# First stage of an AdaLN and feed-forward layer in Strassen's scheme, with x copied to the output by DMA

## What was changed

Batch 0 stays as it is in its products, but q_emb and the modulation run up to two chunks ahead of them, and its rows are added to the output like the others. From batch 1 on, two tiles of 128 rows are a pair; there are 14 pairs of 7 products, each product 12 matmuls of 512 columns over half of the inner dimension. The weight combinations T1, T3, T4 and T2 (`combo_...`) are made once, during batch 0; the combinations of x (`sum_s1` to `sum_s4`) are made for each pair, one pair ahead, in a ring of eight parts. The bias enters PSUM by matmuls of their own (`bias`): one each ahead of products 0 and 2 of every pair, and eight in batch 0. The products are put together in SBUF by copies of ScalarE and additions of VectorE. The modulation moves to ScalarE (`x_mods`). The copy of x to the output is a DMA from DRAM to DRAM (`copy_x`), and GpSimd adds y onto it by a DMA that accumulates. The picks are found in two passes, of six and two batches, in place of four of two. The loops of the first stage are unrolled. The rest of the diff is places in SBUF, semaphore counts and the order of the loads.

```diff
+        def quarter(Q, side, half):
+
+            b, p = Q // 2 + 1, Q % 2
+            home = x_groups[GROUP_HOME[b][half]].rearrange("p (k n) -> p k n", k=4)
+            j = 2 * p + side
+            return home[:, :, j * P:(j + 1) * P]
+
+        def part_source(Q, i):
+
+            return (s1, quarter(Q, 1, 0), quarter(Q, 0, 0), quarter(Q, 0, 1), quarter(Q, 1, 1), s4, s1)[i]
+
+        def part_slot(n):
+            return parts[:, (n + 6) % SLOTS]
...
+            def copy_x(b, half):
+
+                at = bass.ds(b * SEQ + half * (SEQ // 2), SEQ // 2)
+                sp.dma_start(out[at, :], x_rows[at, :]).then_inc(d_x[b % 4], 16)
...
                 pe.wait_ge(d_cond, 16)
                 q_emb(0)
+                q_emb(1)
                 for kc in range(KC):
-                    if kc < KC - 1:
-                        q_emb(kc + 1)
                     pe.wait_ge(x_lo, kc + 1)
                     pe.wait_ge(w_lo, kc + 1)
-                    for j in range(TT - 1):
-                        last = y_chunk(0, kc, j, 2 * j)
+                    if kc == KC - 1:
+                        pe.wait_ge(bias_ok, 2)
+                    for s in range(3):
+                        y_chunk(kc, FIRST_ORDER[s], 2 * s)
                         if kc == KC - 1:
-                            last.then_inc(y_mm, 1)
+                            bias(2 * s, 0, False, True)
+                            bias(2 * s + 1, 2, False, True).then_inc(y_mm, 1)
+                    for mo in (2 * kc + 2, 2 * kc + 3):
+                        if mo < KC:
+                            q_emb(mo)
...
+            def product(Pn, i):
+
+                c = 3 * (Pn % 2)
+                b = (c, c + 1, c + 2, 6, c + 1, c, c + 2)[i]
...
+                if i == 3:
+                    if Pn == 0:
+                        pe.wait_ge(y_relu, TT)
+                    else:
+                        pe.wait_ge(y_copy, 3 * (Pn - 1) + 2)
+                if i == 4:
+                    pe.wait_ge(y_part, 4 * Pn + 1)
+                if i == 6:
+                    pe.wait_ge(y_part, 4 * Pn + 2)
+                if i == 0:
+                    bias(b, 1, True, False)
+                if i == 2:
+                    bias(b, 0, True, False)
+                part = part_slot(PRODUCTS * Pn + i)
+                wt = PRODUCT_W[i]
+                for k in range(4):
+                    last = three(bank(b), (part[:, k, 0, :], part[:, k, 1, :]), (wt[:, k, 0, :], wt[:, k, 1, :]),
+                                 k == 0 and i in (1, 3), k == 3)
+                last.then_inc(x_used, 1)
...
+            def x_mods(b, kcs):
...
-                    act.wait_ge(x_mod, c + 1)
-                    after(act, y_mm, gemm_done)
-                    nc.scalar.activation(xx[:, p, kc, 0, :], xT[:, kc % 4, :], ACT.Copy).then_inc(x_hi, 1)
...
+            def part_hi(Q, i):
+
+                n = PRODUCTS * Q + i
+                act.wait_ge(x_mod, KC * (Q // 2 + 2))
+                if i in (0, 1, 5, 6):
+                    act.wait_ge(x_mix, 4 * Q + {0: 1, 1: 2, 6: 3, 5: 4}[i])
+                if n < SLOTS:
+                    act.wait_ge(y_mm, n // 2 + 1)
+                else:
+                    act.wait_ge(x_used, n - SLOTS + 1)
+                nc.scalar.activation(part_slot(n)[:, :, 0, :], part_source(Q, i), ACT.Copy).then_inc(x_hi, 1)
...
+            def copy_c(Pn):
+                act.wait_ge(x_used, PRODUCTS * Pn + 2)
+                s = 4 + 2 * Pn
+                act.wait_ge(y_score, s - 2)
+                for u in (s, s + 1):
+                    act.wait_ge(d_y[u % 4], 16 * (u // 4))
+                    act.wait_ge(d_out[u % 4], 16 * (u // 4))
+                nc.scalar.activation(z_tile(s + 1)[:, 512:D], bank(3 * (Pn % 2)), ACT.Copy).then_inc(y_copy, 1)
+
+            def copy_a(Pn):
+                act.wait_ge(x_used, PRODUCTS * Pn + 4)
+                nc.scalar.activation(z_tile(4 + 2 * Pn)[:, 0:512], bank(6), ACT.Copy).then_inc(y_copy, 1)
+
+            def copy_b(Pn):
+                act.wait_ge(x_used, PRODUCTS * Pn + 7)
+                b = 3 * (Pn % 2) + 2
+                nc.scalar.activation(z_pairs[Pn % 2][:, 512:1536].rearrange("p (x n) -> p x n", x=2),
+                                     psum[:, b:b + 1, :].broadcast_to([P, 2, 512]), ACT.Copy).then_inc(y_copy, 1)
+
+            def y_out(Pn):
+                for side in range(2):
+                    s = 4 + 2 * Pn + side
+                    act.wait_ge(y_part, 4 * Pn + 3 + side)
+                    if side == 0:
+                        act.wait_ge(y_part, 4 * Pn + 3)
+                    nc.scalar.activation(z_tile(s), z_tile(s), ACT.Relu).then_inc(y_relu, 1)
+                for side in range(2):
+                    y_store(4 + 2 * Pn + side)
...
+            for Pn in range(PAIRS):
+                b = Pn // 2 + 1
+                for i in range(PRODUCTS):
+                    if i == 0 and Pn > 0:
+                        copy_b(Pn - 1)
+                    if i == 0 and Pn % 2 == 1 and b + 1 < BATCH:
+                        x_mods(b + 1, range(4, KC))
+                    if Pn < PAIRS - 1:
+                        part_hi(Pn + 1, i)
+                    if i == 1 and Pn > 0:
+                        y_out(Pn - 1)
+                    if i == 2:
+                        copy_c(Pn)
+                    if i == 4:
+                        copy_a(Pn)
...
-            def x_plus_y(b, j):
-                t = b * TT + j
-                pool.wait_ge(y_relu, t + 1)
-                pool.wait_ge(d_x[j], 16 * b + 16)
-                nc.gpsimd.tensor_tensor(xrow[:, j, :], xrow[:, j, :], y[:, j % 2, :], ALU.add).then_inc(out_row, 1)
+            def x_plus_y(s):
+
+                b, j = tile_of(s)
+                pool.wait_ge(y_relu, s + 1)
+                pool.wait_ge(d_x[b % 4], 32 * (b // 4) + 32)
+                pool.dma_start(out[bass.ds((b * TT + j) * P, P), :], z_tile(s), accum_op=ALU.add).then_inc(d_out[s % 4], 16)
...
+            def sum_s1(Q):
+                dve.wait_ge(x_mod, KC * (Q // 2 + 2))
+                after(dve, x_lo, KC + PRODUCTS * Q)
+                nc.vector.tensor_tensor(s1, quarter(Q, 1, 0), quarter(Q, 1, 1), ALU.add).then_inc(x_mix, 1)
+
...
+            def part_lo(Q, i):
+                n = PRODUCTS * Q + i
+                dve.wait_ge(x_hi, KC + n + 1)
+                part = part_slot(n)
+                nc.vector.tensor_tensor(part[:, :, 1, :], part_source(Q, i), as_f32(part[:, :, 0, :]),
+                                        ALU.subtract).then_inc(x_lo, 1)
+
+            def y_v(Pn):
+
+                dve.wait_ge(y_copy, 3 * Pn + 1)
+                z = z_tile(5 + 2 * Pn)[:, 512:D]
+                nc.vector.tensor_tensor(z, z, bank(3 * (Pn % 2) + 1), ALU.add).then_inc(y_part, 1)
+
+            def y_11(Pn):
+
+                dve.wait_ge(y_copy, 3 * Pn + 2)
+                z = z_tile(4 + 2 * Pn)[:, 0:512]
+                nc.vector.tensor_tensor(z, z, bank(3 * (Pn % 2) + 2), ALU.add).then_inc(y_part, 1)
+
+            def y_rest(Pn):
+
+                dve.wait_ge(y_copy, 3 * Pn + 3)
+                c = 3 * (Pn % 2)
+                z = z_pairs[Pn % 2][:, 512:1536]
+                nc.vector.tensor_tensor(z, z, pair(c), ALU.add).then_inc(y_part, 1)
+                dve.wait_ge(y_part, 4 * Pn + 1)
+                z = z_tile(5 + 2 * Pn)[:, 512:D]
+                nc.vector.tensor_tensor(z, z, bank(c + 2), ALU.add).then_inc(y_part, 1)
+
+            def score(s):
+                b, j = tile_of(s)
+                dve.wait_ge(y_relu, s + 1)
+                after(dve, y_score, s)
+                if s >= 2 * PAIRS:
+                    dve.wait_ge(h_sel, min(s - 2 * PAIRS + 1, 3))
+                nc.vector.scalar_tensor_tensor(junk[:, 0:D], z_tile(s), 1.0, wr_row, ALU.mult, ALU.mult,
...
             for kc in range(KC):
                 modulation(kc)
-                x_chunks(0, 0, (kc,))
-            dve.wait_ge(d_bias, 16)
+                x_first(kc)
+                if kc == 3:
+                    combo_sum(0)
+                if kc == 4:
+                    combo_sum(1)
+                if kc == 5:
+                    combo_lo(0)
+                    bias_own()
+                if kc == 6:
+                    combo_lo(1)
+            bias_rest()
+            combo_sum(2)
+            combo_sum(3)
+            combo_lo(2)
+            combo_sum(4)
+            combo_lo(3)
+            combo_sum(5)
+            x_means(1, 0)
+            combo_lo(4)
+            combo_lo(5)
+            combo_sum(6)
+            combo_sum(7)
+            x_means(1, 1)
             dve.wait_ge(d_wr, 16)
...
+            sum_s1(0)
+            part_lo(0, 0)
+            sum_s3(0)
+            part_lo(0, 1)
+            sum_s2(0)
+            part_lo(0, 2)
+            sum_s4(0)
+            part_lo(0, 3)
+            part_lo(0, 4)
+            part_lo(0, 5)
+            combo_lo(6)
+            combo_lo(7)
+            part_lo(0, 6)
```

(248 more changed lines are left out.)

642 lines of the change are left out of this document (374 added, 268 removed).

## The computation

```python
def cond(v, q, W3, b3, W2, b2):           # v: x, 8 x 512 x 1024; q: 8 x 512
    q_emb = relu(q @ W3 + b3)
    x = (n * v + v_sum) * q_emb[:, None, :]   # n = 512, v_sum: sum of v over the rows
    return relu(x @ W2 + b2)              # W2: 1024 x 1024

def ffn(hidden, ...):                     # hidden = y = cond(...)
    scores = hidden @ w_router            # the 64 best rows of each batch are picked, 512 in all
    # attention with rotary angles over the picked rows, then a gated feed-forward of 4096
    # output = hidden, with the picked rows replaced by gate * processed + (1 - gate) * picked

out = x + ffn(cond(x, cond_1024, ...), ...)
```

## The kernel as it stood

| what | value |
|---|---|
| time, median of 3 runs | 1269.29 us (1268.15 to 1269.94) |
| time of the profiled execution | 1268.64 us |
| its span in the profile | 1266.4 us |
| TensorE busy | 1234.0 us (97%) |
| VectorE busy | 886.0 us (70%) |
| ScalarE busy | 506.7 us (40%) |
| GpSimd busy | 462.5 us (37%) |
| HBM read, written | 126.08 MB, 37.75 MB |
| mean granted clock of TensorE | 0.997 |

### One profiled run, no edit

One profiled execution on the slowest core, in us unless ns is written; L12 is line 12 of the kernel. 1 busy time (PEld: TensorE's weight loads), 2 busy tenths in 40 slices (PEclk: granted clock), 3 DMA queues, 4 the chain that ended last, 5 costly groups with the idle time before them and its releaser, 6 DMA issues.

```text
span 1266.4 us, 18880 instructions
## 1 busy us (share of the span) xinstructions
PE 1234.0 (97%) x6960; PEld 1075.5 (85%) x6960; DVE 886.0 (70%) x1117; ACT 506.7 (40%) x823; POOL 462.5 (37%) x202
## 2 busy tenths in 40 slices
PE   7989999999999999999989999999999999999998
PEld 6868888888887888888868879999999999888886
DVE  3686775867768477777784569999888888544443
ACT  3443333242233144544453245555455555422220
POOL 3333333233348243343444443232222222544442
PEclk9999999999999999999999999999999999999999
DMA  8576455565644111111113243315232240342231
GB/s 283 187 236 217 165 199 199 178 209 198 233 174 167 54 54 64 50 50 66 50 50 117 100 166 134 134 67 200 76 126 113 89 152 16 109 159 97 99 99 66
DMA packets 50127, 164.72 MB, mean 130 GB/s; under 512 B 5392, under 2 KB 5520, under 8 KB 50064
## 3 DMA queue, kind: packets, MB, share of 16 engines
q1 hardware_dynamic: 41856, 133.96, 30.8%
q10 hardware_dynamic: 5712, 20.97, 4.2%
q0 software_dynamic: 2496, 8.91, 2.1%
HBM read 126.08 MB, written 37.75 MB: 129 GB/s over the span
## 4 chain that ended last, share of the span: by engine, by line
PE 84%; DVE 10%; issue 3%; ACT 2%; DMA 0%; ACTq 0%; SPq 0%; DVEq 0%; POOLq 0%; POOL 0%
PE psum L432 28%; PE psum L434 27%; PE psum L433 27%; PE psum L595 1%; DVE plain L1555 1%; DVE split L1784 1%; DVE split L1583 1%; DVE plain L1567 1%; ACT split L991 1%; DVE plain L1395 0%; DVE plain L1436 0%; DVE plain L1415 0%; DVE split L1400 0%; DMA plain<-wstream 0%; DVE small L1434 0%
## 5 line engine op out<-in xcount | busy, mean ns | idle before, releaser
L432 PE MATMUL psum<-split 128*128 128x512 f32 (+3 forms) x1936 | 660.5, 341 | 14.4 <-DVE plain L1415 4.8
L434 PE MATMUL psum<-split 128*128 128x512 f32 (+3 forms) x1936 | 649.6, 336 | 0.0
L433 PE MATMUL psum<-split 128*128 128x512 f32 (+3 forms) x1936 | 649.4, 335 | 0.0
L432 PEld LDWEIGHTS psum<-split 128*128 128x128 f32 x1936 | 368.5, 190 | 62.1 <-issue 10.6
L434 PEld LDWEIGHTS psum<-split 128*128 128x128 f32 x1936 | 368.3, 190 | 37.4
L433 PEld LDWEIGHTS psum<-split 128*128 128x128 f32 x1936 | 368.9, 191 | 33.1
L1239 POOL TENSOR_TENSOR split<-plain,split 128x1024 fp32r<-128x1024 f32 x60 | 148.2, 2479 | 109.6 <-ACT split L866 61.3
L1246 POOL TENSOR_TENSOR plain<-plain 128x1024 f32<-128x1024 f32 x32 | 109.2, 3411 | 214.2 <-ACT plain L887 206.7
L1354 POOL TENSOR_TENSOR split<-ffn_raw,split 128x1024 fp32r<-128x1024 f32 x30 | 76.0, 2534 | 233.8 <-ACT split L1140 233.8
L1822 DVE TENSOR_TENSOR m_parts<-plain,m_parts 128x512 fp32r<-128x512 f32 x32 | 68.6, 2150 | 84.6 <-ACT m_parts L1169 84.6
L1364 POOL TENSOR_TENSOR split<-down_raw,split 128x1024 fp32r<-128x1024 f32 x32 | 77.7, 2429 | 87.2 <-ACT split L1178 87.2
(11 more groups left out here) (135 smaller groups left out, 1290.1 us busy)
## 6 DMA issues: line engine op xcount, KB each, us to landing
plain<-wstream SPq DMA_DIRECT2D x60, 512.0 KB, 3.5
ffn_raw<-wstream SPq DMA_DIRECT2D x30, 1024.0 KB, 6.7
plain<-x_t SPq DMA_DIRECT2D x64, 256.0 KB, 2.7
plain<-x_rows SPq DMA_DIRECT2D x32, 512.0 KB, 5.2
out<-plain SPq DMA_DIRECT2D x32, 512.0 KB, 4.1
down_raw<-wstream SPq DMA_DIRECT2D x32, 512.0 KB, 3.4
y_middle<-plain ACTq DMA_DIRECT2D x16, 512.0 KB, 2.7
y_first<-plain ACTq DMA_DIRECT2D x8, 512.0 KB, 5.8
```

Of the source, the lines that this page charges most:

```text
L432: nc.tensor.matmul(out_ap, w_hl[0], x_hl[0], start=start, stop=False, skip_group_check=True)
L433: nc.tensor.matmul(out_ap, w_hl[0], x_hl[1], start=False, stop=False, skip_group_check=True)
L434: return nc.tensor.matmul(out_ap, w_hl[1], x_hl[0], start=False, stop=stop, skip_group_check=True)
```

## Forecast, written ahead of the run

TensorE bounds the first stage, but late y_v reads were to eat the saving: -30 (products) + 30 (pairs) + 6 (top-k) - 4 (start) + 12 (first pair) + 3 (end) = +17, rounded down to 1280 us, range 1258 to 1296.

## Measured

New time over old: 1.027, so slower.

The changed kernel takes 1303.22 us, median of 4 runs (1301.34 to 1305.27), against 1269.05 us (1268.15 to 1269.94): a ratio of 1.027, interval 1.0251 to 1.0288, 34.2 us slower. The profiled execution took 1305.27 us, the slowest of the four; its span is 1303.5 us.

What follows compares the result with a forecast made beforehand.

Steps and rivals of the forecast that it cites:

- the ends of the stage: At the first stage's end, biases and ReLUs follow the last product: some 3 us lost.
- a circle: Within a pair, the fifth product, due 11.3 us in, needs y_v, which in-order queues finish at about 13.2 us.
- Size of the waits: Late y_v over 13 pairs costs 30 us, plus 12 in the first pair and about 6 for top-k rounds.
- odd pairs: y_v 2.7 us late, where four modulations on ScalarE take the place of y_rest.
- even ones: Even pairs: y_v done at about 13.2 us with hand-overs, 2 us late for the fifth product.
- the first: First pair: y_v, behind weight combinations, scores and the next pair's first parts, about 23 us in, 12 us lost.
- the pairs with top-k rounds: The top-k rounds, now in two pairs, add about 6 us.
- Batch 0 was to win 4 us: At the start, modulation ahead of the products may win back some of the 4.8 us wait after batch 0, say 4.
- Bias products: In batches 1 to 7, 36 bias products on TensorE, counted with the other products at 0.226 us each.

## Review

### Why the prediction missed: the waits were seen, the lower clock behind them and the ends of the stage were not

The change made the kernel slower because the fifth product of a pair accumulates onto a half-done bank, a bank of PSUM that VectorE must first read (y_v), and that read stands in an in-order queue behind work for the next pair: 30.9 us of waits and 11 us more at half clock, against 38 us of products saved. With y_v alone moved ahead the kernel took 1287.9 us. With both reads of half-done banks cut (their sums left out) it took 1281.1 us, 22.1 less than the changed one; the other 12 us of the loss were not switched off by one run.

- **Direction and mechanism: right.** The prediction said 1280 us (1258 to 1296), slower, by a circle from the end of a pair through copy_b, y_rest or the modulations, sums, parts, ReLUs and score to y_v. The trace shows that string step by step. In the odd pair that starts at 149.52 us it took 14.4 us, where the forecast had 14.0 (11.3 and 2.7). There y_v began at 163.2 us though its operand was ready at 161.3: a low part, a score and a sum stood ahead of it on VectorE. The Trainium skill, page "TensorE: Matmul & The Clock Gate", section "Architectural detail: the array is 16× 32×32, not 1× 128×128", says that the queues of ScalarE and VectorE are strictly first in, first out; the trace agrees.
- **Size of the waits: too large.** The prediction gave 2.7 us to odd pairs, 2 to even ones, 12 to the first and 6 to the pairs with top-k rounds, 48 in all. Measured: 2.2 to 3.4, with 4.1 in the top-k pair, 0.3, and 10.45; 30.9 in all. The even pairs were the main error: in the one that starts at 172.39 us the fifth product fell due 12.1 us in, not 11.3, since two longer bias products stand ahead of it, and y_v was done after 12.4, not 13.2.
- **The clock: a term left out.** Waits of over 2 us for y_v were in six of seven cases followed by matmuls at the lower clock (granted clock 0.51 after the first), which with those behind other waits cost 12.4 us where the kernel before had 1.4. The trace of before showed it after its one wait of 4.8 us, and the prediction gave it no price. This and the ends are the steps that failed.
- **The ends: too small.** Biases and ReLUs at the end of the stage were put at 3 us. Picks, transposes and breaks grew by 12, from 8.8 to 21.0 us, among them 6.3 for the last angle transposes. Batch 0 was to win 4 us, less 1.8 for its bias products, and its stretch grew from 56.7 to 58.7 us: the 4.8 us wait behind it did go, but its eight bias products took some 3.7 us, a wait for q_emb 1.3, and the lower clock 1.3 more than before. The reordered modulation was not tried alone.
- **Bias products: mis-sized, but not what put the time out of the range.** They were counted as 36 ordinary products of 0.226 us. One of 4 rows among the products costs 0.63 us; those in the pairs cost 17.6 us instead of 6.3. The kernel before had shown that price: its matmuls of two rows cost 0.63 us each as well. Padded with zeros to 128 rows they did run at the usual 0.23 us, and the kernel took 1308.5 us: both bias products of a pair stand ahead of the fifth product, so what they give back goes into the wait for y_v (39.2 us) and into the lower clock behind it (17.8). The Trainium skill, page "TensorE: Matmul & The Clock Gate", section "🎯 Why this matters for your kernels", says that a single matmul of 32 rows takes the time of one of 128. Between 128-row ones, a 4-row one here does not; the measurement decides.
- **Transfers: not thought of.** With the copy of x and the accumulation cut, the kernel took 1294.4 us, 8.9 less. The loads of x_t landed after 6.5 us, 4.7 with both cut and 2.7 in the kernel before, and they delay ScalarE at the head of the string. Which of the two transfers counts is not shown.

The prediction's sum was +17 us, rounded down to +11. Waits over-counted by 17 us hid nearly half of the 11 us each for bias and clock and the 9 and 4 us at the two ends, so the sum came out nearer than its terms: that is luck. And the costs do not add, as the sum took them to: closing the bias gaps gave nothing on top of y_v moved ahead (1289.0 us with both, 1287.9 without) or of the reads cut (1280.2 and 1281.1), since the string through ScalarE and VectorE then set the pace. No run shortened that string itself, for instance by taking the four modulations of the odd pairs off ScalarE.

### What to carry to other kernels

Where a product accumulates onto a bank that another engine must first read, string together every step that stands ahead of the read in the in-order queues, hand-overs included, and set it against the time to that product; with engines 56 to 61% busy the string can still be longer. A saving on TensorE is worth something only down to the length of that string, so the read is to be moved off it before anything else is shortened; here that gave 15.4 us, and the next read of a half-done bank then held TensorE up. And a short, odd-shaped matmul is to be priced by the gaps around it, in a trace that already holds one, and not by its columns.

### What the runs showed of the hardware

- A matmul with 4 rows in the midst of 128-row ones made gaps of 0.32, 0.42 and 0.34 us where the pace is 0.2265; padded with zeros to 128 rows it ran at that pace. Two matmuls of 2 rows in the kernel before cost the same 0.63 us each.
- After a wait of TensorE of 10.45 us the granted clock was 0.51 for 6 us; stretches at half pace followed waits of 2.15 us too, though not one of 2.26.
- 512 KB stored by an accumulating DMA took 8.1 us to land, 5.2 when stored plainly with the copy of x cut as well; the plain store before, issued by SyncE, took 4.1.
- A modulation with scale and bias from memory took ScalarE 0.73 us a piece (2.92 for four in a row), where a copy of that size took 0.63.
